# A field network in split float32: inputs of a half dealt to partitions as 4p + b in place of four blocks of 32

## The diff under test

Within a half of 512 inputs, feature 4p + b now goes to partition p of block b; before, it was 128i + 32b + r to partition 32i + r of block b. A pair of weight blocks in that order becomes one transfer over all 128 partitions, both for the loads and for the adding loads of GpSimd. VectorE's turns read their columns with a step of four elements, ScalarE and VectorE read the weight columns with a step of four when they split `Wn2`, `Wa2` and `Wo2` (one instruction for a pair where there were two), and the turn of the result writes with a step of four. The output of a half is stored only when all four of its blocks are turned, the second half by two queues. The biases of the dealt order are loaded directly, later and by three transfers, the others by three transfers in place of twelve.

```diff
+    def spread_src(w, row0, k, cols):
+        row = row0 + k // HB * HALF
+        return w[row:row + HALF, cols].rearrange("(p b) n -> p b n", b=HB)[:, k % HB:k % HB + 2, :]
-    def spread_src(w, row0, k, cols, i):
-        row = row0 + k // HB * HALF + i * P + k % HB * Q
-        return w[row:row + 2 * Q, cols].rearrange("(u r) n -> r u n", r=Q)

     def load_spread(eng, w, row0, k, cols, fill):
-        for i in range(NQ):
-            eng.dma_start(raws[fill.slot][i * Q:(i + 1) * Q], spread_src(w, row0, k, cols, i)
-                          ).then_inc(w_landed[fill.slot], DMA)
+        eng.dma_start(raws[fill.slot], spread_src(w, row0, k, cols)).then_inc(w_landed[fill.slot], DMA)
+    def store(eng, half, quarters):
+        eng.wait_ge(res_ready, (half + 1) * HB)
+        for i in quarters:
+            col = half * HALF + i * P
+            eng.dma_start(out[:, col:col + P].rearrange("(j c) h -> c j h", c=Q),
+                          res[i * Q:(i + 1) * Q, half, :, :]).then_inc(stored, DMA)
...
-        for half, first, last in ((0, 0, HB), (1, 0, HB // 2), (1, HB // 2, HB)):
-            sp.wait_ge(res_ready, half * HB + last)
-            (four stores, columns first * 32 to last * 32 of each 128)
+        store(sp, 0, range(NQ))
+        store(sp, 1, (0, 1))
...
     def unspread(t):
-        return t.rearrange("p (i b r) -> p i b r", i=NQ, b=HB)
+        return t.rearrange("p u (n b) -> p u b n", b=HB)
     def spread(t):
-        return t.rearrange("p (b i r) -> p i b r", i=NQ, b=HB)
+        return t.rearrange("p u (b n) -> p u b n", b=HB)
...
             if is_spread:                                      # w_hi, ScalarE
-                for u in range(2):
-                    ins = nc.scalar.copy(spread(to[:, u, :]), unspread(raw[:, u, :]))
+                ins = nc.scalar.copy(spread(to), unspread(raw))
...
+        store(act, 1, (2, 3))                                  # ScalarE's queue, at its end
...
             nc.vector.transpose(to.rearrange("p b (j c) -> p b j c", c=Q),
-                                src[:, :, b * Q:(b + 2) * Q].rearrange("p j (b r) -> p b j r", r=Q)
+                                src.rearrange("p j (r b) -> p b j r", b=HB)[:, b:b + 2, :, :]
...
             if is_spread:                                      # w_lo, VectorE
-                for u in range(2):
-                    ins = nc.vector.tensor_tensor(spread(lo[:, u, :]), unspread(raw[:, u, :]),
-                                                  spread(hi[:, u, :]), ALU.subtract)
+                ins = nc.vector.tensor_tensor(spread(lo), unspread(raw), spread(hi), ALU.subtract)
...
-                nc.vector.transpose(res[:, half, :, b * Q:(b + 1) * Q],
+                nc.vector.transpose(res[:, half, :, :].rearrange("p j (r b) -> p b j r", b=HB)[:, b, :, :],
                                     res_t[:, blk, :].rearrange("p (j c) -> p j c", c=Q)
```

More of the change, by code:

```diff
@@ L78, in raw_fills @@
         for p in range(PER_STEP[0]):
-            fill((0, (m, k), p), first_slot + p, NQ, pair_of(0, last, p))
+            fill((0, (m, k), p), first_slot + p, 1, pair_of(0, last, p))
     n = 2
@@ L87, in raw_fills @@
         for p in range(PER_STEP[2]):
-            fill((2, step, p), slots[step][p], NQ, pair_of(2, last, p))
+            fill((2, step, p), slots[step][p], 1, pair_of(2, last, p))
     for n in range(OR0, PAIRS):
-        fill(n, (2, 0, 1)[(n - OR0) % 3], NQ if n < OUT0 else 1, n)
+        fill(n, (2, 0, 1)[(n - OR0) % 3], 1, n)
     return fills
@@ L103, in raw_sums @@
                 slot = FILLS[layer, 4 if step == 4 else 1, p].slot
-                summed[slot] += DMA if layer == 1 else QUADS
+                summed[slot] += DMA
                 sums[layer, step, p] = summed[slot]
@@ L145, in build @@
     xlo = nc.alloc_sbuf_tensor("x_lo", [P, 4, B], F32R).ap()
-    bias = nc.alloc_sbuf_tensor("bias", [P, BLK, BLK], F32).ap()
-    bias_rows = nc.alloc_sbuf_tensor("bias_rows", [Q, 2, P], F32).ap()
+    bias = nc.alloc_sbuf_tensor("bias", [P, NQ, BLK], F32).ap()
+    bias_rows = nc.alloc_sbuf_tensor("bias_rows", [Q, P], F32).ap()
+    bias_fields = nc.alloc_sbuf_tensor("bias_fields", [P, 3, BLK], F32).ap()
     idx_i = nc.alloc_sbuf_tensor("idx_i", [P, FIELDS], I32).ap()
@@ L209, in build @@
     small_landed = sem("biases_landed")
+    fields_bias_landed = sem("biases_of_field_order_landed")
     idx_landed = sem("indices_landed")
@@ L382, in _ @@
                 field_half(SPARE, n - OUT0 - 2)
-        for half, first, last in ((0, 0, HB), (1, 0, HB // 2), (1, HB // 2, HB)):
-            sp.wait_ge(res_ready, half * HB + last)
[L386 to L391, removed]
+        store(sp, 0, range(NQ))
+        store(sp, 1, (0, 1))
+        sp.wait_ge(stored, 2 * NQ * DMA)
     @block.gpsimd
@@ L401, in _ @@
             nc.gpsimd.memset(count[:, n:n + 1], float(n)).then_inc(constants_ready, 1)
-        nc.gpsimd.memset(bias_rows[:, :, :], 0.0).then_inc(bias_cleared, 1)
+        nc.gpsimd.memset(bias_rows[:, :], 0.0).then_inc(bias_cleared, 1)
         def add_block(layer, step, p):
@@ L416, in add_block @@
             else:
[L417 to L420, removed]
+                pool.dma_start(raws[fill.slot], spread_src(WEIGHTS[layer], row0, blk, half_cols(m)),
+                               accum_op=ALU.add).then_inc(w_summed[fill.slot], DMA)
         pool.wait_ge(bias_cleared, 1)
[L423 to L430, removed]
+        for n, b in enumerate((bn1, ba1, bo1)):
+            pool.dma_start(bias_rows[n * BLK:(n + 1) * BLK, :], b.rearrange("(b n) -> b n", n=P)
+                           ).then_inc(small_landed, DMA)
+        pool.wait_ge(pairs_done, 8)
+        for n, b in enumerate((bn2, ba2, bo2)):
+            pool.dma_start(bias_fields[:, n, :].rearrange("p (h b) -> p h b", h=2),
+                           b.rearrange("(h p b) -> p h b", h=2, b=HB)).then_inc(fields_bias_landed, DMA)
         for layer in (1, 2):
@@ L573, in keep, with layer_bias @@
             nc.scalar.copy(to, psum[(even(layer) + step) % 2]).then_inc(act_read, 1)
+        def layer_bias(layer, blk):
+            tile = bias_fields[:, 0, :] if layer == 1 else bias[:, layer // 2, :]
+            return tile[:, blk:blk + 1]
         def output(layer, m, n, from_banks):
@@ L580, in output @@
                 ins = nc.scalar.activation(to[:, b, :], src, func, scale=-1.0 if m else 1.0,
-                                           bias=bias[:, layer, m * HB + b:m * HB + b + 1]
+                                           bias=layer_bias(layer, m * HB + b)
                                            ).then_inc(c_ready, 1)
@@ L612, in _ @@
                             if layer == 0 and step == 4:
-                                act.wait_ge(bias_ready, 2 * NQ)
+                                act.wait_ge(bias_ready, NQ)
+                            if layer == 1 and step == 4:
+                                act.wait_ge(fields_bias_landed, 3 * DMA)
                             act.wait_ge(dve_read, DVE_READS * layer + step - 3)
@@ L636, in or_hidden @@
                 nc.scalar.activation(hid[:, BLK + blk, :], psum[1 - half][:, b, :], ACT.Relu,
-                                     bias=bias[:, 4, blk:blk + 1]).then_inc(c_ready, 1)
+                                     bias=bias[:, 2, blk:blk + 1]).then_inc(c_ready, 1)
         for n in range(OUT0, PAIRS):
@@ L823, in biases_of_rest @@
         def biases_of_rest():
-            dve.wait_ge(bias_ready, 2 * NQ)
-            nc.vector.scalar_tensor_tensor(btot[:, :], bias[:, 3, :], 2.0, bias[:, 5, :],
+            dve.wait_ge(fields_bias_landed, 3 * DMA)
+            nc.vector.scalar_tensor_tensor(btot[:, :], bias_fields[:, 1, :], 2.0, bias_fields[:, 2, :],
                                            ALU.mult, ALU.add).then_inc(step_sem, 1)
@@ L832, in turn_biases @@
         def turn_biases():
-            dve.wait_ge(small_landed, 12 * DMA)
+            dve.wait_ge(small_landed, 3 * DMA)
             for i in range(NQ):
[L835 to L838, removed]
+                nc.vector.transpose(bias[i * Q:(i + 1) * Q, :, :].rearrange("p n b -> p (n b)"),
+                                    bias_rows[:, i * Q:(i + 1) * Q]).then_inc(bias_ready, 1)
         rest_done = [0]
```

## The computation

```python
x_not = take(x, not_idx, axis=1)                      # x: (512, 8, 1024), two fields
t     = tanh(relu(x_not @ Wn1 + bn1) @ Wn2 + bn2)
iv    = x with the fields not_idx replaced by t
pair_fuse(pairs, W1, b1, W2, b2):                     # W1: (2048, 1024), W2: (1024, 1024)
    v = concat(iv[:, pairs[:, 0]], iv[:, pairs[:, 1]])
    return relu(v @ W1 + b1) @ W2 + b2
out = (sum of pair_fuse over two "and" pairs and one "or" pair
       + the fields in no pair) / count               # (512, 1024), float32
```

## The kernel as it stood

| quantity | value |
|---|---|
| time, median of 3 runs | 507.56 us (507.29 to 508.73) |
| profiled execution: its own time | 507.78 us |
| profiled execution: span | 505.6 us |
| TensorE, matmuls, busy | 493.9 us, 98% of the span |
| VectorE busy | 370.5 us, 73% |
| ScalarE busy | 224.0 us, 44% |
| GpSimd busy | 73.9 us, 15% |
| DMA | 70.69 MB, mean 140 GB/s |
| granted TensorE clock | 0.996 of full speed |

### Profiler output for the unedited kernel

One profiled execution on the slowest core, in us unless ns is written; L12 is line 12 of the kernel. 1 busy time (PEld: TensorE's weight loads), 2 busy tenths in 40 slices (PEclk: granted clock), 3 DMA queues, 4 the chain that ended last, 5 costly groups with the idle time before them and its releaser, 6 DMA issues.

```text
span 505.6 us, 5942 instructions
## 1 busy us (share of the span) xinstructions
PE 493.9 (98%) x2134; PEld 400.7 (79%) x2134; DVE 370.5 (73%) x379; ACT 224.0 (44%) x265; POOL 73.9 (15%) x107
## 2 busy tenths in 40 slices
PE   8979999999999999999999999999999999999995
PEld 3667788888878888888888888888888888888884
DVE  4899989657689645665686769665787778886654
ACT  2345466655456635344554536423323263433430
POOL 6000001112000064995250000000000000000000
PEclk9999999999999999999999999999999999999998
DMA  7999207997621799797797326944233295233423
GB/s 158 226 225 214 55 25 175 274 236 131 158 84 41 179 228 220 114 150 111 169 228 185 83 84 133 195 112 105 83 106 102 84 217 157 83 93 116 113 55 83
DMA packets 73645, 70.69 MB, mean 140 GB/s; under 512 B 10592, under 2 KB 49552, under 8 KB 73616
## 3 DMA queue, kind: packets, MB, share of 16 engines
q1 hardware_dynamic: 65184, 57.17, 48.1%
q0 software_dynamic: 7680, 12.61, 15.2%
q10 hardware_dynamic: 752, 0.53, 0.4%
HBM read 68.19 MB, written 2.10 MB: 139 GB/s over the span
## 4 chain that ended last, share of the span: by engine, by line
PE 82%; DVE 8%; DMA 3%; SPq 3%; issue 1%; ACT 1%; DVEq 0%; ACTq 0%
PE acc L994 82%; DMA w_raw<-in_L_rec_Wn 2%; DVE x_lo L702 2%; SPq L287 1%; DVE tiles L659 1%; DMA tiles<-in_L_rec_Wn 1%; DVE w_lo L694 1%; SPq L255 1%; DVE w_lo L697 1%; SPq L125 1%; DVE tiles L972 1%; DVE tiles L968 1%; DVE tiles L748 0%; DVE tiles L752 0%; DVE tiles L728 0%
## 5 line engine op out<-in xcount | busy, mean ns | idle before, releaser
L994 PE MATMUL acc<-x_hi,w_hi 128*128 128x512 f32 x704 | 273.6, 390 | 4.3 <-DVE w_lo L697 2.7
L994 PE MATMUL acc<-x_lo,w_hi 128*128 128x512 f32 x704 | 274.0, 389 | 0.2 <-DVE x_lo L702 0.2
L994 PE MATMUL acc<-x_hi,w_lo 128*128 128x512 f32 x704 | 273.9, 389 | 0.0
L994 PEld LDWEIGHTS acc<-x_hi,w_hi 128*128 128x128 f32 x704 | 132.0, 188 | 35.3 <-issue 8.3
L994 PEld LDWEIGHTS acc<-x_lo,w_hi 128*128 128x128 f32 x704 | 132.1, 188 | 27.9 <-issue 0.6
L994 PEld LDWEIGHTS acc<-x_hi,w_lo 128*128 128x128 f32 x704 | 132.1, 188 | 27.5
L702 DVE TENSOR_TENSOR x_lo<-tiles,x_hi 128x1024 fp32r<-128x1024 f32 x68 | 82.9, 1219 | 23.1 <-ACT x_hi L555 20.0
L555 ACT CAST x_hi<-tiles 128x1024 fp32r<-128x1024 f32 (+1 forms) x68 | 71.3, 1049 | 57.7 <-PE acc L994 37.1
L549 ACT CAST w_hi<-w_raw 128x1024 fp32r<-128x1024 f32 x39 | 40.9, 1049 | 81.0 <-PE acc L994 78.9
L697 DVE TENSOR_TENSOR w_lo<-w_raw,w_hi 128x1024 fp32r<-128x1024 f32 x39 | 47.6, 1220 | 37.4 <-ACT w_hi L549 37.4
L547 ACT CAST w_hi<-w_raw 128x512 fp32r<-128x512 f32 x48 | 27.4, 619 | 55.9 <-PE acc L994 54.3
(11 more groups left out here) (68 smaller groups left out, 171.6 us busy)
## 6 DMA issues: line engine op xcount, KB each, us to landing
tiles<-in_r_field_vectors SPq DMA_DIRECT2D x48, 256.0 KB, 7.7
w_raw<-in_L_rec_Wo SPq DMA_DIRECT2D x64, 128.0 KB, 2.9
w_raw<-in_L_rec_Wa SPq DMA_DIRECT2D x60, 128.0 KB, 3.1
landing<-in_r_field_vectors SPq DMA_DIRECT2D x24, 256.0 KB, 5.5
w_raw<-in_L_rec_Wa POOLq DMA_DIRECT2D x48, 128.0 KB, 7.9
w_raw<-in_L_rec_Wa SPq DMA_DIRECT2D x8, 512.0 KB, 3.8
w_raw<-in_L_rec_Wo SPq DMA_DIRECT2D x8, 512.0 KB, 3.8
tiles<-in_L_rec_Wn SPq DMA_DIRECT2D x24, 128.0 KB, 6.8
```

What stands on the lines that cost most here:

```text
L994: return nc.tensor.matmul(banks[:, b, :], w[:, b * P:(b + 1) * P], x_tile, start=start, stop=stop, skip_group_check=True)
```

## A guess before measuring

The prediction took the tensor engine to bound the kernel, so only start and end could move its time: 507.6 - 2.0 (start) + 0.6 (end) = 506.2 us, range 504.0 to 522.0.

## Measured

New time over old: 1.0551, so slower.

The kernel takes 535.82 us (534.69 to 537.72) where it took 507.84 us (507.29 to 508.73): a ratio of 1.0551, 95% interval 1.0533 to 1.0568. The profiled execution after has a span of 534.7 us, 29.1 us longer than before.

A forecast was written before the change was run, and what follows sets the result against it.

The forecast's parts named there:

- The failed step: VectorE's stepped accesses: assumed that a step of four elements costs the vector engine nothing, which no row showed.
- The rival that came true: VectorE's turns and weight pairs: stepped reads take a second cycle per element, about 522 us; chance a little over a third.
- The start: First weights: one issue in place of four brings them forward, taking back 2.0 us of a 2.7 us wait.
- The end: Last output: all of it waits for the last turn, twice the bytes follow by two queues; 0.6 us lost.
- The sum without the step: Whole kernel, if stepped accesses cost VectorE nothing: 507.6 - 2.0 + 0.6 = 506.2 us.
- That the tensor engine never waits in the steady part: Apart from the first pairs and last four banks it never waits, so fewer transfers or instructions there buy nothing.

## Afterwards

### Why the prediction was wrong

The prediction said 506.2 us, 1.4 us faster than before, with a range up to 522; the kernel took 535.82. For all of the change but the step its sum held in total, partly by luck; its assumption about the step is what failed.

- **The failed step: that a step of four elements costs the vector engine nothing.** This is the main cause of the outcome. With every step of four replaced by adjacent elements, and all transfers as changed, the kernel takes 505.92 us, so the steps cost 29.9 us. A turn went from 1.233 to 2.00 us, VectorE's part of a weight pair to 2.01 us where adjacent elements take 1.22, ScalarE's to 2.05 us where they take 1.05. With a step of two the turn takes 1.232 us and the kernel 506.07 us. The Trainium skill, "Advanced Engine Details and Errata", section Memory Cachelines, says that SBUF has cachelines of 16 bytes and that at least two hits on a line are needed to absorb its access latency. By that rule a step of four float32 is penalised and one of two is not, and the runs agree with both halves of it: a turn took 2.00 and 1.23 us.
- **The rival that came true was sized too low.** The prediction named this cost as the strongest way to a slower kernel, at about 522 us. For each instruction it charged too much (2.28 us for a turn, 2.26 for a pair); in total too little, because it charged VectorE alone. With the turns and VectorE's part of the weights stepped, the losses measured one by one (11.8 and 5.2 us) add up to 522.9 us, an estimate, as no run had just these two; the other 12.9 us come only with ScalarE's step beside them. The rival left out that ScalarE's part of the split goes from two instructions of 0.62 us to one of 2.05 us, and that the two parts stand one behind the other in a chain of a pair: with both stepped, a pair of the output phase took 5.6 us where its matmuls need 5.44. With the turns plain, ScalarE's step alone cost 4.3 us, VectorE's alone 5.2 us, both 14.2 us. The steps in the turns alone cost 11.8 us, 7 of them in the first layer, where VectorE was nearly full already.
- **The start: 2.0 us back from a wait of 2.7 us for low weights.** Right, and a little more was there: without the steps that wait is gone, and the tensor engine is 2.4 us ahead of the kernel of before at the second layer and 2.9 us at the third. In the changed kernel this gain is drowned by the longer turns.
- **The end: 0.6 us lost.** Right in kind, too small. From the last matmul to the end of the span it was 5.9 us before (499.7 to 505.6) and is 7.6 us without the steps (496.8 to 504.4): the later, larger store costs 1.7 us. With the steps it is 8.7 us, as each of the last turns takes 1.09 us where it took 0.71.
- **The sum without the step: 506.2 us.** Measured, with the steps taken out: 505.92 us. Errors of 0.9 us at the start and 1.1 us at the end, in opposite directions, made this closer than its terms: that part was luck.
- **That the tensor engine never waits in the steady part.** Nearly true of the kernel of before, which has one wait of 0.33 us in the second layer, and nearly true after from the third layer to the output, where the lag behind the kernel of before stays between 20.8 and 21.5 us. It was no licence for the second layer and the output phase: there the longest chain behind a pair, and in stretches VectorE's load (with its step alone in the weights it is busy 22.6 of 22.7 us late in the second layer), left less room than the busy share (73% for VectorE before) let one think.

### What to carry to other kernels

Before a layout saves transfers by having engines pick elements apart, look at the distance in bytes between one element and the next: here 8 bytes were free for VectorE, and 16 bytes made 128x1024 float32 take 2.0 us in place of 1.2 on VectorE and 2.05 in place of 1.05 on ScalarE. All of the change but the step (fewer transfers, later biases, a later store) was worth about 1.9 us, the step cost 29.9. And where two engines prepare a tile one behind the other through a ring of two, add up their times along the chain of one tile and set the sum against the consumer's time for a tile; busy shares of a whole phase hide that limit, and short stretches in which an engine is full, until they are passed.

### What the runs showed of the hardware

The step in the writes costs as it does in the reads: the turn of the result reads adjacent elements and writes with a step of four, and its 128x512 take 1.09 us where they took 0.71; with a step of two they take 0.712 us. The group in the kernel after:

```profile
L979 DVE STREAM_TRANSPOSE tiles<-tiles 128x512 f32<-128x512 f32 x8 | 8.7, 1091 | 0.3
```

One of the waits cost more than its own length. In the second layer of the kernel after, the tensor engine stood still for 3.3 us and then ran its matmuls 0.43 us apart, where 0.23 us is usual; the timeline, around the wait and 5 us later:

```profile
124.23 0.39 PE L1001 MATMUL acc<-x_hi,w_lo 128*128 128x512 f32 x1
127.93 0.76 PE L1001 MATMUL acc<-x_hi,w_hi 128*128 128x512 f32 x1 [3.31 <-DVE w_lo L704]
128.49 0.63 PE L1001 MATMUL acc<-x_lo,w_hi 128*128 128x512 f32 x1
128.92 0.63 PE L1001 MATMUL acc<-x_hi,w_lo 128*128 128x512 f32 x1
...
133.77 0.40 PE L1001 MATMUL acc<-x_hi,w_lo 128*128 128x512 f32 x1
134.00 0.40 PE L1001 MATMUL acc<-x_hi,w_hi 128*128 128x512 f32 x1
```

The granted clock of the stretch from 128 to 136 us is 0.66, a mean of both levels, 1.2 and 2.4 GHz; the pair took 8.1 us in place of 5.5. With the step left in the split of the weights alone the same happened after a wait of 3.25 us (granted clock 0.63 from 120 to 128 us). Behind the three later waits of the kernel after, of 2.56, 2.51 and 1.82 us, the clock stayed at 1.00. So a stall of the second layer cost some 2.6 us beyond its own length once. With the step in ScalarE's part of the weights alone, or in VectorE's alone, no wait of the second layer was over 1.72 us and the clock stayed at 1.00, which is part of why the two cost more together (14.2 us) than apart (4.3 and 5.2).
